# A new order of work in the recurrent stage of a four-layer kernel, and spreads in two fp32r parts

**Profile.** How to read it: one execution, slowest core, us unless ns; L and a number is a source line. 1 busy time by engine, 2 the same in 40 slices (tenths; PEclk the granted TensorE clock), 3 DMA queues, 4 the chain that set the end, 5 groups by cost and what they waited for, 6 DMA issues and landing times. The chain is left out here.

```text
span 4866.7 us, 47419 instructions
## 1 busy us (share of the span) xinstructions
PE 4002.5 (82%) x16000; PEld 1856.3 (38%) x16000; DVE 2896.8 (60%) x4588; ACT 1506.5 (31%) x3087; POOL 1448.3 (30%) x1087
## 2 busy tenths in 40 slices
PE   6787869579687887868789787758998998998999
PEld 3443535223233333323333332224543543543453
DVE  5765748459776867767686777813812830750570
ACT  5574838211111111111111111104712721541550
POOL 1010010148455464545545455612002001000100
PEclk9998989889898998979889898879999999999999
DMA  5031321110010101101010110123112212211211
GB/s 130 18 76 35 59 59 35 61 44 27 25 44 35 61 35 54 51 26 44 35 61 35 38 50 26 44 104 96 48 61 84 62 44 75 70 62 56 78 39 69
DMA packets 117514, 262.39 MB, mean 54 GB/s; under 512 B 22528, under 2 KB 76672, under 8 KB 99712
## 3 DMA queue, kind: packets, MB, share of 16 engines
q1 hardware_dynamic: 115664, 254.58, 17.0%
q10 hardware_dynamic: 1584, 4.47, 0.2%
HBM read 215.47 MB, written 43.52 MB: 53 GB/s over the span
## 5 line engine op out<-in xcount | busy, mean ns | idle before, releaser
L1198 POOL TENSOR_TENSOR rw_S<-rw_S,rw_recept 128x512 f32<-128x512 f32 x512 | 700.0, 1374 | 745.5 <-DVE rw_S L964 659.0
L964 DVE TENSOR_TENSOR_SCAN rw_S<-rw_decay,rw_s,rw_kv 128x512 f32<-128x512 f32 x512 | 756.0, 1490 | 9.0
L888 PE MATMUL psum<-rw_xf,rw_w 128*128 128x512 f32 x1280 | 609.5, 624 | 67.5 <-POOL rw_xf L1234 49.2
L888 PEld LDWEIGHTS psum<-rw_xf,rw_w 128*128 128x128 f32 x1280 | 248.7, 200 | 404.4 <-issue 382.5
L1683 POOL TENSOR_TENSOR l_part<-l_part,l_parts 128x512 f32<-128x512 f32 x48 | 55.5, 1157 | 1138.0 <-ACT l_parts L1635 1138.0
L435 ACT ACTIVATE l_p<-l_nz,l_nmax 128x512 f32<-128x512 f32 x512 | 367.0, 720 | 56.7 <-DVE l_nmax L371 55.6
L1652 ACT ACTIVATE l_p<-l_nz,l_nmax 128x1024 f32<-128x1024 f32 x256 | 295.0, 1153 | 246.2 <-DVE l_nmax L1575 244.6
L277 PE MATMUL psum<-ident,l_p 128*128 128x128 f32 x2048 | 323.8, 282 | 48.7 <-ACT l_pT L427 44.9
L371 DVE CUSTOM_DVE_ANT_0 l_nz<-psum,l_mask 128x512 f32<-128x512 f32 x512 | 332.1, 685 | 42.6 <-PE psum L287 28.7
L958 DVE TENSOR_TENSOR rw_kv<-psum,rw_key 128x1024 f32<-128x1024 f32 x256 | 312.0, 1219 | 41.0 <-PE psum L812 34.3
L812 PE MATMUL psum<-rw_value,rw_pick 32*128 32x512 f32 x1024 | 305.5, 679 | 33.2 <-DVE rw_kv L958 33.2
(11 more groups left out here) (202 smaller groups left out, 5912.4 us busy)
## 6 DMA issues: line engine op xcount, KB each, us to landing
rw_w<-in_rw_w SPq DMA_DIRECT2D x64, 1024.0 KB, 4.8
l_stack<-k_parts SPq DMA_DIRECT2D x384, 64.0 KB, 1.9
l_stack<-in_l_m SPq DMA_DIRECT2D x32, 512.0 KB, 3.5
k_parts<-l_parts SPq DMA_DIRECT2D x36, 384.0 KB, 2.5
q_parts<-l_parts SPq DMA_DIRECT2D x32, 384.0 KB, 4.1
l_qs<-q_parts SPq DMA_DIRECT2D x96, 128.0 KB, 4.5
l_stack<-q_parts SPq DMA_DIRECT2D x384, 32.0 KB, 1.8
rw_xf<-x_scratch SPq DMA_DIRECT2D x8, 1024.0 KB, 6.9
```

Of the source, the lines that this page charges most:

```text
L888: mm = pe_.matmul(ps, weight[:, k, m * P:(m + 1) * P], x[:, k, :], start=k == 0, stop=k == CT - 1)
L964: dve_.tensor_tensor_scan(S[:, T % SLOTS, 1:L + 1], side["decay"][:, g, :], kvb[:, T % 2, :], side["s0"][:, g, j:j + 1], ALU.mult, ALU.add ...
L1198: pool_.tensor_tensor(S[:, T % SLOTS, 0:L], S[:, T % SLOTS, 0:L], sides[item % 2]["recept"][:, g, :], ALU.mult).then_inc(sem["rS_ready"], 1)
```

**Starting point.**

| | before |
|---|---|
| median of 3 runs | 4869.73 us (4866.46 to 4874.9) |
| profiled execution | 4868.62 us |
| its span | 4866.7 us |
| PE busy | 4002.5 us (82%), 16000 instructions |
| DVE busy | 2896.8 us (60%) |
| ACT busy | 1506.5 us (31%) |
| POOL busy | 1448.3 us (30%) |
| mean granted clock of PE | 0.905 |
| `rw_w` loads | 64 of 1024 KB, 4.8 us each to landing |

**Reference program.**

```python
xa = _ln(x, ln1_w, ln1_b)
sx = shift(xa, prev) - xa
t = tanh((xa + sx * maa_x) @ maa_w1)               # low rank, five parts
xw, xk, xv, xr, xg = (xa + sx * (maa_f + t_f @ maa_w2_f) for f in 5)
w = exp(-exp(time_decay + tanh(xw @ decay_w1) @ decay_w2))
r, k, v, g = xr @ Wr.T, xk @ Wk.T, xv @ Wv.T, silu(xg @ Wg.T)
# per head, along the sequence, state 16 x 16:
#   a = k_t v_t^T;  out_t = r_t (u * a + s);  s = a + w_t * s
y = groupnorm(outs) * gn_w + gn_b
x = x + (y * g) @ Wo.T
xc = _ln(x, ln2_w, ln2_b); sxc = shift(xc) - xc
rr = sigmoid((xc + sxc * fmaa_r) @ fWr.T)
kk = square(relu((xc + sxc * fmaa_k) @ fWk.T))
x = x + rr * (kk @ fWv.T)
```

**Change tried.** The single list of units becomes two streams, the next item's front (now with its gate projection, so the gate projection of an item is done an item earlier) and the last item's back together with the norm of the item after next. At each step the first unit that is ready by a table of producers and lags (`needed`, in steps) is taken, the front stream first, up to a budget. Feed-forward rows go to `xa` and `sx` (the shift buffers) in place of `key` and `decay`. Vectors and initial states are loaded once at the start of the stage. The value tile is split into a high and a low fp32r part (ACT, POOL), and a spread pair is four fp32r matmuls accumulated two and two, in place of two fp32 ones. The core of the diff:

```diff
-COSTS = {"stats": 1.4, "rsqrt": 1.2, "turn": 0.7, "ffn_mix": 3.0, "xx": 3.0, "lora": 3.4, "rank": 3.4, "decay": 0.9,
-         "mix": 1.0, "gemm": 3.4}
+AHEAD, MOST = 3, 8.0
+COSTS = {"split": 0.0, "stats": 0.0, "rsqrt": 0.0, "turn": 0.6, "ffn_mix": 0.0, "xx": 0.0, "lora": 3.4, "rank": 3.4, "decay": 0.9,
+         "mix": 0.9, "gemm": 3.4}
...
+def front_units(item):
+
+    return (turn_units("front", item) + [("xx", item), ("lora", item, 0), ("lora", item, 1)]
+            + mix_units(item, DECAY) + mix_units(item, KEY) + [("rank", item)] + mix_units(item, VALUE)
+            + [("decay", item, c) for c in range(CT)] + gemm_units(item, W_K) + mix_units(item, RECEPT)
+            + gemm_units(item, W_V) + mix_units(item, GATE) + gemm_units(item, W_R) + gemm_units(item, W_G))
+
+
+def back_units(item):
+
+    return (gemm_units(item, W_O) + norm_units("back", item) + turn_units("back", item)
             + [("ffn_mix", item, W_FK), ("ffn_mix", item, W_FR)]
             + gemm_units(item, W_FK) + gemm_units(item, W_FR) + gemm_units(item, W_FV))
 
 
+LAST = CT - 1
+
+
+def needed(unit):
+
+    kind, item = unit[0], unit[1]
+    if kind in ("front", "back") and unit[2] == "turn" and unit[3] == 0:
+        needs = [((kind, item, "rsqrt", 2), 4)]
+        if kind == "front":
+            needs.append((("gemm", item - 3, W_FV, LAST), 0))
+        else:
+            needs.append((("mix", item + 2, GATE, LAST), 3))
+        return needs
+    if kind == "front" and unit[2:] == ("stats", 0):
+        return [(("gemm", item - 3, W_FR, LAST), 2), (("gemm", item - 1, W_R, LAST), 2)]
+    if unit[2:] == ("rsqrt", 1):
+        return [((kind, item, "rsqrt", 0), 1)]
+    if kind == "front" and unit[2:] == ("rsqrt", 2):
+        return [((kind, item, "rsqrt", 1), 1)]
+    if kind == "back" and unit[2:] == ("rsqrt", 2):
+        return [(("gemm", item + 2, W_R, LAST), 0), ((kind, item, "rsqrt", 1), 1)]
+    if kind == "xx":
+        return [(("front", item, "turn", LAST), 1)]
+    if kind == "ffn_mix":
+        return [(("back", item, "turn", LAST), 1), (("gemm", item + 2, W_G, LAST), 0)]
+    if kind == "lora":
+        return [(("xx", item), 4)]
+    if kind == "mix" and unit[2] == DECAY:
+        return [(("lora", item, 1), 1)]
+    if kind == "rank":
+        return [(("mix", item, DECAY, LAST), 4)]
+    if kind == "decay":
+        return [(("rank", item), 1)]
+    if kind == "gemm" and unit[3] == 0:
+        return {W_K: [(("mix", item, KEY, LAST), 4)], W_V: [(("mix", item, VALUE, LAST), 4)],
+                W_R: [(("mix", item, RECEPT, LAST), 4), (("gemm", item - 2, W_O, LAST), 0)],
+                W_G: [(("mix", item, GATE, LAST), 4)], W_O: [(("group", item, LAST, GATE_Y), 3)],
+                W_FK: [(("ffn_mix", item, W_FK), 5)], W_FR: [(("ffn_mix", item, W_FR), 5)],
+                W_FV: [(("gemm", item, W_FK, LAST), 4)]}[unit[2]]
+    return []
+
+
...
+class Order:
+
+
+    def __init__(self):
+        self.events, self.at, self.groups = [], {}, []
+        self.weights, self.open = [], None
+
+    def put(self, unit, at):
+        self.events.append(unit)
+        self.at[unit] = at
+        if unit[0] == "gemm":
+            if unit[3] == 0:
+                self.weights.append(unit[1:3])
+            self.open = unit[:3] if unit[3] < LAST else None
+
+    def ready(self, unit, at, streams, hurry=False):
+
+        for need, lag in needed(unit):
+            if need in self.at:
+                if not hurry and at < self.at[need] + lag:
+                    return False
+            elif need[0] == "group" or any(need in s for s in streams):
+                return False
+        if unit[0] == "gemm" and unit[3] == 0:
+            if self.open is not None:
+                return False
+            if len(self.weights) >= 2 and not hurry:
+                return at >= self.at[("gemm", *self.weights[-2], LAST)] + 1
+        return True
+
...
+    def beside(self, item):
+
+        front = front_units(item + 1) if item + 1 < ITEMS else []
+        back = (back_units(item - 1) if item else []) + (norm_units("front", item + 2) if item + 2 < ITEMS else [])
+        streams = [front, back]
+        left, budget = sum(cost(u) for s in streams for u in s), 0.0
         for n in range(NREC):
             T = item * NREC + n
             if n % 2 == 0 and T + 2 < ITEMS * NREC:
-                events.append(("spread", T // 2 + 1))
+                if n == NREC - 2:
+                    while any(streams):
+                        ready = [s for s in streams if s and self.ready(s[0], T, streams, True)]
+                        self.put(ready[0].pop(0), T)
+                    self.put(("split", item + 1, 0), T)
+                self.events.append(("spread", T // 2 + 1))
             if n % 4 == 0:
-                events.append(("first", T // 4))
-            events.append(("recur", T))
-            group_steps(T)
-            budget += max(left - budget, 0.0) / (NREC - 1 - n) if n < NREC - 1 else left
-            while at < len(units) and cost(units[at]) / 2 <= budget:
-                if units[at][0] == "gemm" and units[at][2] == W_O and any(entry[0] == units[at][1] for entry in groups):
-                    budget = 0.0
+                self.events.append(("first", T // 4))
+            self.events.append(("recur", T))
+            if n % RS == RS - 6 and n // RS + 1 < CT:
+                self.put(("split", item, n // RS + 1), T)
+            self.group_steps(T)
+            budget = min(budget + max(left, 0.0) / max(NREC - AHEAD - n, 1), MOST)
+            while True:
+                ready = [s for s in streams if s and self.ready(s[0], T, streams)]
+                ready = [s for s in ready if not cost(s[0])] or (ready if budget > 0 else [])
+                if not ready:
                     break
-                budget -= cost(units[at])
-                left -= cost(units[at])
-                events.append(units[at])
-                at += 1
-            reads(T)
+                unit = ready[0].pop(0)
+                budget -= cost(unit)
+                left -= cost(unit)
+                self.put(unit, T)
+            self.reads(T)
+        for s in streams:
+            assert not s
+
+def timeline():
+    order = Order()
+    order.in_order(norm_units("front", 0) + front_units(0) + [("split", 0, 0)] + norm_units("front", 1), -1)
+    order.events.append(("spread", 0))
+    for item in range(ITEMS):
+        order.beside(item)
     last = ITEMS * NREC
     for T in range(last, last + 6):
-        reads(T)
+        order.reads(T)
     for T in range(last + 6, last + 30):
-        group_steps(T)
-    return events + last_units(ITEMS - 1)
+        order.group_steps(T)
+    order.in_order(back_units(ITEMS - 1), last + 30)
+    return order.events
...
-        pick = sb("rw_pick", [P, 4, P])
+        pick = sb("rw_pick", [P, 4, P], F32R)
+        value_parts = sb("rw_value_parts", [P, 2, 2, L], F32R)
...
+        def squares(m):
+
+            return xa[:, m, 1:L + 1]
+
+        def receptance(m):
+
+            return sx[:, m, :]
 
...
+
+            def load_lora(layer):
+                for dst, src in ((w1[:, :, :], t["rw_w1"][layer]), (w2[:, :, :], t["rw_w2"][layer]),
+                                 (dw1[:, :, :], t["rw_dw1"][layer]), (dw2[:, :], t["rw_dw2"][layer])):
+                    sp_.dma_start(dst, src).then_inc(sem["lora_loaded"], 16)
 
             load_front(0)
+            for dst, src in ([(vec[:, layer, :, :], t["rw_vec"][layer]) for layer in range(NL)]
+                             + [(prev[:, b, :, :], t["prev"][b]) for b in range(B)] + [(s0[:, b, :, :], t["s0"][b]) for b in range(B)]):
+                sp_.dma_start(dst, src).then_inc(sem["consts_loaded"], 16)
+            load_lora(0)
             send_weights()
+            sp_.dma_start(xw[:, :, :], xs[0]).then_inc(sem["x_loaded"], 16)
             used += [False] * len(counts.weights)
             for e in events:
+                if e == ("mix", B - 1, GATE, CT - 1):
+                    sp_.wait_ge(sem["ring_mm"], counts("ring_mm", *e))
+                    load_lora(1)
                 if e[0] != "gemm" or e[3] != CT - 1:
                     continue
                 item, w = e[1:3]
                 sp_.wait_ge(sem["ring_mm"], counts("ring_mm", *e))
                 used[counts.weight[item, w] + 2] = True
                 send_weights()
-                if w == W_FR and item + 2 < ITEMS:
-                    load_front(item + 2)
-                if w == W_G and item == 0:
-                    load_front(1)
-                if w == W_K and item:
-                    if item >= 2:
-                        sp_.wait_ge(sem["x_stored"], 16 * (item - 1))
-                    sp_.dma_start(xw[:, :, :], xs[(item - 1) % B]).then_inc(sem["x_loaded"], 16)
+                if w == W_R and item < 2:
+                    load_front(item + 1)
+                if w == W_FR and item + 3 < ITEMS:
+                    load_front(item + 3)
```

(103 more changed lines are left out.)

74 lines of the change are left out of this document (30 added, 44 removed).

**Forecast.** It took PE and DVE work, both allowing about 210 us an item, plus remaining waits as the bound. 4870 - 210 (six middle items) - 50 (first and last) + 20 (longer start, splits) = 4630 us, range 4520 to 4770.

**Effect.** New time over old: 0.9747, so faster.

The changed kernel takes 4747.37 us (median of 4 runs, 4743.19 to 4749.49) against 4869.1 us before, a ratio of 0.9747 with a 95% interval of 0.973 to 0.9764: 122 us faster. The forecast was 4630 us, so about half of the forecast gain of 239 us (from the 4869 us before) came.

What follows compares the result with a forecast made beforehand.

Steps and rivals of the forecast that it cites:

- PE stands behind producers, and the new order fills that: Recurrent stage: the next item's early-ready projections fill PE's stands of 8.53 and 9.22 us; six middle items save 35 us each.
- Both engines allow about 210 us: Recurrent stage, per item: PE and DVE work both fit about 210 us; with waits left, 235 us expected for middle items.
- PE's 208 us (221 less 13): PE work per item: 221 us at the full clock from tiles, spreads and an estimated 70 us, less 13 for cheaper spreads.
- DVE's 195 us: DVE work per item: 64 scans of 1483 ns and 32 products of 1219 ns, 134 us, with the rest some 195.
- DVE cannot shrink: Recurrent stage: DVE's scans and products, 134 us an item, stay as they are; with the rest some 195 us.
- 0.4 us off each spread pair, 13 us an item: PE's 256 spread pairs: more passes of a cheaper type take 0.4 us off each 1.13 us pair, 13 us an item.
- First and last item save 25 each: First and last of eight items in the recurrent stage: with half the side work, each saves 25 us, 50 in all.
- The longer start costs 20: Ahead of the recurrence: one projection more, together with the added splits, costs about 20 us.
- It would end slower if the new order only moved the waits: Recurrent stage: PE and DVE hold each other up through three PSUM banks, POOL's split delays reads; 4900 us, chance slower 0.08.

**Why the prediction was right in its direction and half right in its size.**

**The main cause.** The kernel went from 4869 to 4747 us, 122 us less, because the new sequence of units lets PE work where it stood. With the new order and the old fp32 spreads it took 4770.4 us, 101 of the 122 us, and PE's idle time in the recurrent stage fell from 426 to 321 us. (That kernel also kept the moved buffers and loads; no run takes them apart from the order.) With the fp32r spreads and their splits alone in the old order it took 4872.8 us, ratio 1.0005 (0.9995 to 1.0016): nothing.

**"PE stands behind producers, and the new order fills that": right, and mis-sized.** The forecast allowed six middle items (an item is one batch of one layer, 64 steps of the recurrence) to fall from about 270 to 235 us, 35 saved in each, 210 in all. They measured 283 to 286 us before and 254 to 266 after; the six together saved 138 us, 23 each. This is the step that failed most, by 72 of the 117 us that are missing. What stood in the way was the new table of lags, the least number of steps between a unit and the one that needs it. After the norm, the first mix and the feed-forward mix it keeps the next unit 4 or 5 steps away, and at those steps the other stream has nothing to give: behind the norm and the first mix its next unit is the output projection, which needs the last group of the item behind, and behind the feed-forward mix it is used up. PE then has only spreads (value rows copied over the partitions) and reads (sums of the states), and waits for scans, products and splits: 83 us of such stands before, 300 after. With four of these lags cut to two steps, and nothing else changed, the kernel took 4655.8 us, 92 us less than the change, these stands fell to 170 us, and a middle item took 249 us. The six middle items then took 1487 us after 1710 before the change: 223 saved, 37 each, a little more than the 210 of the forecast, though from 285 and not from 270 us.

**"Both engines allow about 210 us": right for PE, wrong for DVE.** PE's 208 us (221 less 13) measured 216 busy in a middle item. DVE's 195 us were 205 before the change and 219 after it, more than the 210 us that were said to be allowed, so 235 us left 16 for all waits. The nearest that a run with the full products came is the 249 us with the short lags, with DVE busy 216 of them.

**The rival cause for the missing gain, slower DVE, does not hold.** DVE went from 1601 to 1680 us busy in the stage, with 32 instructions fewer in it, and its 512 scans from 1490 to 1616 ns. It looks like the culprit: the forecast had said that DVE cannot shrink, and left out that it can grow. But with POOL's product with the receptance cut to a quarter of its columns DVE is busy 1454 us in the old order and 1459 in the new one, and the kernels took 4734.0 and 4609.0 us: the old order lost 137 us by the cut and the new one 138, so the difference between the orders stays (125 us with the short product, 122 with the full one). POOL's presence is a price on both; in the whole time it takes no part of the gain.

**"0.4 us off each spread pair, 13 us an item": right for the instruction, wrong for the time.** A spread pair (the value rows of two steps) took 0.73 us in place of 1.13, the 0.40 that were forecast. But these are PE's busy microseconds, and the sum took them as kernel time. With the price of the splits on ACT and POOL in the balance, they were worth nothing in the old order (PE busy 65 us less, idle 65 us more, granted clock 0.85 in place of 0.88), and in the new one about 23 us of 98. The waits of spreads for DVE's products stood at 126 us in the new order with the old spreads; with the new ones they were 91 us, and 59 more were for the split: PE reached the same places earlier and stood there. In the old order some 39 of 104 us also went into slower matmuls.

**"First and last item save 25 each": wrong, by 41 of the missing 117 us.** The first took 210.5 us after 206.9, the last 204.6 after 216.9: 9 us in both. The forecast had halved their side work, but DVE was already busy 186 of 207 us in the first and 185 of 217 in the last, so they had little room. With POOL's products cut to a quarter in the new order these two fell by 28 and 26 us, where the six in the middle fell by 13.5 each; so POOL's products hold these two more than the others. With the short products the change saved 26 us in the two together in place of 9.

**"The longer start costs 20": right.** The first scan came 21.5 us later. The tail behind the last scan, which the sum had not changed, grew by 4 us; over the kernels measured here it lies between 1716 and 1728 us without an order in it, so this is not laid to the change.

**"It would end slower if the new order only moved the waits": in part true.** Waits did move, from 8.5 us at the output projection and 9.2 us at the turns (the transposes after a norm) to 8.3 us at the first spread, 9.5 and 8.5 us at reads. They got shorter in sum rather than equal, 426 to 394 us. Moving the split of an item's first value tile four steps ahead took 7 us off, with overlapping intervals, though the profile charged 59 us to waits for splits: these fell to 3 us, and the waits of spreads for DVE's product rose from 91 to 137, as that product comes behind the next norm's burst on DVE.

Not settled: how POOL's cost divides between the memory path that it shares with DVE and its queue. With POOL's product cut to a quarter of its columns the kernel took 4609.0 us; with a multiplication of 384 columns of zeros behind each, that nobody waited for, 4710.6 us. That brought back 102 of the 138 us, and it does both.

**What to carry to other kernels.**

Fewer busy microseconds on the busiest engine can be worth nothing where it stands for another (here 65 us less busy, and 65 us more idle): price a cheaper instruction by the wait that comes behind it, and let a kernel with only that part decide. In a list with lags, look for the steps where no stream has a ready unit; an engine that stands in front of the main loop's own work is starved by the list, and here four lags of two or three steps more cost 92 us. A wait charged to one producer is worth only its distance to the next one that is due.

**What the runs showed of the hardware.**

POOL and DVE slow each other by kind of instruction. A scan takes 1281 ns on average with POOL quiet and up to 2380 beside it, and POOL's product of 512 columns took between 1081 and 2196 ns. DVE's product of 1024 columns, with one operand in PSUM, took 1218 to 1221 ns on average in all of these kernels, and no single one over 1227 ns. The Trainium skill, page "SBUF — State Buffer", section "SBUF: two separate sides", says that the shared pair is an exclusive lock held for the whole instruction, and that a DVE instruction with two inputs in SBUF contends with a POOL instruction that reads SBUF. The trace agrees: the longest scan, 2.38 us at 1841.49 us of the changed kernel, had the whole of a POOL product beside it (from 1841.51, 1.28 us) and took 1.10 us more than an undisturbed one, and the product with an input in PSUM is not touched.

Small DVE instructions suffer too: between scans, one step of the square root on 32 columns took 0.19 us where it began just ahead of POOL's product or behind it, and 1.15 us at 2277.0 us of the changed kernel, where POOL was multiplying; it ended within 0.05 us of POOL's product:

```profile
2276.78 0.19 DVE L1060 SCALAR_TENSOR_TENSOR rw_rstd<-rw_rstd 128x32 f32<-128x32 f32 x1
2277.01 1.15 DVE L1062 SCALAR_TENSOR_TENSOR rw_rstd<-rw_rstd 128x32 f32<-128x32 f32 x1
2278.19 0.19 DVE L1058 SCALAR_TENSOR_TENSOR rw_rstd<-rw_rstd 128x32 f32<-128x32 f32 x1
```

```profile
2276.81 1.30 POOL L1320 TENSOR_TENSOR rw_S<-rw_S,rw_recept 128x512 f32<-128x512 f32 x1 [1.25 <-DVE rw_S L1053]
```

Four fp32r matmuls of 32 rows and 512 columns, on two groups of rows, took 0.73 us, where two fp32 ones (also four records) took 1.13.
